# Start of a one-core adaLN block: conditions loaded from ScalarE's queue, first loads in two transfers each, 10 warm-up products in place of 14

**Profiler page.** How to read it: one execution, slowest core, us unless ns; L and a number is a source line. 1 busy time by engine, 2 the same in 40 slices (tenths; PEclk the granted TensorE clock), 3 DMA queues, 4 the chain that set the end, 5 groups by cost and what they waited for, 6 DMA issues and landing times.

```text
span 264.2 us, 3669 instructions
## 1 busy us (share of the span) xinstructions
PE 250.9 (95%) x1306; PEld 185.3 (70%) x1306; DVE 113.4 (43%) x392; ACT 77.0 (29%) x149; POOL 104.2 (39%) x93
## 2 busy tenths in 40 slices
PE   7899989999999999999999999999999999999950
PEld 2467867999989997667668567667577676586640
DVE  2599989999898542212212122212122122131220
ACT  4164777773423222221120221120221301212100
POOL 1111428610234466506714608707418508034060
PEclk9999999999999999999999999999999999999995
DMA  6997999999942374603631604613606605114132
GB/s 212 370 414 250 340 417 417 378 383 407 330 110 31 42 162 97 138 27 29 154 60 20 129 32 47 155 41 40 142 3 70 170 0 56 48 7 53 20 40 27
DMA packets 22477, 38.74 MB, mean 147 GB/s; under 512 B 4276, under 2 KB 17972, under 8 KB 21304
## 3 DMA queue, kind: packets, MB, share of 16 engines
q0 software_dynamic: 7808, 13.23, 27.5%
q1 hardware_dynamic: 14648, 25.25, 26.4%
HBM read 26.85 MB, written 11.61 MB: 146 GB/s over the span
## 4 chain that ended last, share of the span: by engine, by line
PE 80%; DVE 6%; ACT 4%; POOL 2%; DMA 2%; issue 2%; SPq 0%; POOLq 0%; DVEq 0%; ACTq 0%
PE bank L903 37%; PE bank L928 18%; PE bank L940 5%; PE bank L747 3%; PE bank L890 3%; PE bank L915 3%; DMA wmod<-wmod_in 2%; PE bank L725 2%; PE bank L761 2%; POOL out L511 2%; PE bank L767 2%; PE bank L716 1%; PE bank L789 1%; DVE xhat_late L1238 1%; PE bank L733 1%
## 5 line engine op out<-in xcount | busy, mean ns | idle before, releaser
L903 PE MATMUL bank<-work,experts 128*128 128x128 f32 (+1 forms) x512 | 116.4, 381 | 0.0
L903 PEld LDWEIGHTS bank<-work,experts 128*128 128x128 f32 x512 | 77.1, 191 | 29.3 <-ACT work L659 0.3
L511 POOL DMA_INDIRECT out<-xhat_late,row_to x28 | 43.9, 1566 | 78.6 <-DVE xhat_late L1329 72.8
L928 PE MATMUL bank<-experts,x 128*128 128x256 f32 x192 | 42.8, 379 | 0.0
L928 PEld LDWEIGHTS bank<-experts,x 128*128 128x128 f32 x192 | 36.2, 190 | 5.6
L680 ACT ACTIVATE first_slot_hots<-bank 128x384 f32<-128x384 f32 (+1 forms) x22 | 11.4, 519 | 50.6 <-PE bank L903 45.6
L680 ACT ACTIVATE stateT<-bank 128x384 f32<-128x384 f32 (+1 forms) x22 | 11.4, 519 | 50.4 <-PE bank L903 45.3
L511 POOL DMA_INDIRECT out<-x,row_to x8 | 13.4, 1679 | 31.7 <-DVE x L1329 19.1
L1323 DVE TENSOR_TENSOR x<-stateT,bank 128x384 f32<-128x384 f32 x16 | 8.9, 555 | 35.6 <-PE bank L903 33.5
L1323 DVE TENSOR_TENSOR x<-first_slot_hots,bank 128x384 f32<-128x384 f32 x16 | 8.9, 554 | 34.9 <-PE bank L903 34.9
L499 POOL DMA_INDIRECT wmod<-h_gb_comb_rows,row_from x15 | 14.6, 971 | 4.6 <-issue 4.6
(11 more groups left out here) (185 smaller groups left out, 275.1 us busy)
## 6 DMA issues: line engine op xcount, KB each, us to landing
experts<-w_in SPq DMA_DIRECT2D x8, 1024.0 KB, 11.6
experts<-w_in SPq DMA_DIRECT2D x8, 512.0 KB, 11.7
out<-x SPq DMA_DIRECT2D x4, 512.0 KB, 11.2
h_gb_comb_rows<-mod_all SPq DMA_DIRECT2D x4, 512.0 KB, 17.5
wmod<-wmod_in SPq DMA_DIRECT2D x2, 768.0 KB, 5.6
mod_all<-mod_rows SPq DMA_DIRECT2D x1, 1536.0 KB, 7.5
x<-x_in SPq DMA_DIRECT2D x2, 512.0 KB, 5.4
x<-x_in SPq DMA_DIRECT2D x1, 1024.0 KB, 9.2
```

Source lines behind the costliest of these rows:

```text
L511: pool.indirect_dma_start(out, bass.IndirectOffsetOnAxis(ap=row_to[:, c:c + 1], axis=0), y_of_tile(s), None, compute_op=ALU.add)\
L903: last = pe.matmul(ps[st % 2][:, n * u.width:(n + 1) * u.width], w[:, c0:c0 + P], rowsT[u.number % 2][:, k * u.width:(k + 1) * u.width], s ...
L928: last = pe.matmul(y_ps[s % 2][:, 0:D], actT(u)[:, k * u.width + t * P:k * u.width + (t + 1) * P], w[:, c0:c0 + D], start=(k == 0), stop=( ...
```

**Timings so far.**

- time, median of 3: 266.01 us
- the profiled execution's own time: 265.91 us
- its span: 264.2 us
- TensorE matmul busy: 250.9 us (95%)
- VectorE busy: 113.4 us (43%)
- ScalarE busy: 77.0 us (29%)
- GpSimd busy: 104.2 us (39%)
- mean DMA rate: 147 GB/s
- chain that ended last, by engine: PE 80%, DVE 6%, ACT 4%, POOL 2%, DMA 2%, issue 2%

**Computes.**

```python
# x: (4, 512, 256); c: (4, 256); wmod: (256, 6 * 256)
mod = (silu(c) @ wmod).reshape(4, 6, 1, -1)
sa, ca, ga, sb, cb, gb = (mod[:, n] for n in range(6))
ga = (2 * (ga >= 0) - 1) * maximum(abs(ga), 0.25)
gb = (2 * (gb >= 0) - 1) * maximum(abs(gb), 0.25)
h = layernorm(x) * (1 + ca) + sa
state = tanh(einsum('bsd,nd->bsn', h, B))
x = x + ga * (einsum('bsn,dn->bsd', state, C) + D * h)
h = layernorm(x) * (1 + cb) + sb
# 8 experts, the best two of each token by the router's logits, gated and summed
x = x + gb * moe(h, gate_w, w1, w2, w3)
```

**Patch.** The load of the conditions is issued from ScalarE's queue, not from SyncE's. Batch 0's rows come in two transfers of two tiles (256 KB) each, with a semaphore each; VectorE's statistics wait for the first before tile 0 and for the second before tile 2. The first half of the modulation's weights comes in two transfers by columns: columns 0 to 511 of each 128-row chunk (512 KB), and columns 512 to 767 (256 KB). TensorE's modulation products wait for them one by one. TensorE makes 10 warm-up products.

```diff
-            sp.dma_start(cond[:, :], cond_in).then_inc(cond_loaded, 16)
-            sp.dma_start(tiles(x, 0, 1), x_rows(x_in, 0, 1)).then_inc(x_first_loaded, 16)
-            sp.dma_start(wmod[:, 0:half], wmod_in[:, 0:half]).then_inc(wmod_a_loaded, 16)
+            for n in range(2):
+                j = n * PB // 2
+                sp.dma_start(by_tile(x[:, j * D:(j + PB // 2) * D]),
+                             x_in[j * P:(j + PB // 2) * P, :].rearrange("(j p) d -> p j d", p=P)).then_inc(x_first_loaded[n], 16)
+            for n, (c0, c1) in enumerate(((0, 2 * D), (2 * D, MROW))):
+                sp.dma_start(wmod[:, 0:half].rearrange("p (k c) -> p k c", c=MROW)[:, :, c0:c1],
+                             wmod_in[:, 0:half].rearrange("p (k c) -> p k c", c=MROW)[:, :, c0:c1])\
+                    .then_inc(wmod_a_loaded[n], 16)
...
         @block.scalar
         def _(act):
+            act.dma_start(cond[:, :], cond_in).then_inc(cond_loaded, 16)
             act.wait_ge(cond_loaded, 16)
...
-            def mod_rows(ps, half):
-
-                for n, (col0, width) in enumerate(((0, 512), (512, 256))):
+            def mod_rows(ps, half, parts=(0, 1)):
+
+                for n in parts:
+                    col0, width = ((0, 512), (512, 256))[n]
...
             pe.wait_ge(warm_set, 1)
-            keep_warm(14)
+            keep_warm(10)
             pe.wait_ge(cond_done, 1)
-            pe.wait_ge(wmod_a_loaded, 16)
-            mod_rows(row_a_ps, 0).then_inc(row_a_ready, 1)
+            pe.wait_ge(wmod_a_loaded[0], 16)
+            mod_rows(row_a_ps, 0, (0,))
+            pe.wait_ge(wmod_a_loaded[1], 16)
+            mod_rows(row_a_ps, 0, (1,)).then_inc(row_a_ready, 1)
...
             def statistics(b):
 
                 for q in range(PB):
+                    if b == 0 and q % 2 == 0:
+                        dve.wait_ge(x_first_loaded[q // 2], 16)
                     last = dve.bn_stats(stats[:, q * 6:(q + 1) * 6], x_tile(b, q))
...
-            dve.wait_ge(x_first_loaded, 16)
             statistics(0)
             normalize(0)
```

More of the change, by code:

```diff
@@ L277, in build @@
         cond_loaded = sem("cond_loaded")
-        x_first_loaded = sem("x_batch0_loaded")
+        x_first_loaded = [sem(f"x_batch0_half{n}_loaded") for n in range(2)]
         x_second_loaded = sem("x_batch1_loaded")
@@ L281, in build @@
         small_loaded = sem("small_weights_loaded")
-        wmod_a_loaded = sem("wmod_a_loaded")
+        wmod_a_loaded = [sem(f"wmod_a_part{n}_loaded") for n in range(2)]
         wmod_b_loaded = sem("wmod_b_loaded")
```

**Predicted.** The prediction took the first loads to bound the kernel's start, which shortens by the smaller of the weights' and rows' gains, each 0.7 to 1.1 us. Sum: 266.0 less 0.9 is 265.1 us, range 264.2 to 266.3.

**Effect.** New time over old: 1.0048, so close to no change.

The changed kernel takes 267.72 us (median of 22 executions, 265.6 to 269.8), the kernel before 266.09 us (22, 265.56 to 267.85), the ratio is 1.0048 (95% interval 1.003 to 1.0067): slower by half a per cent, where 265.1 us was predicted. The ratio goes by means, with one slow execution of the 22 left out; the medians alone give 1.006. The profiled execution took 268.02 us over a span of 266.3 us, 2.1 us more than the span of before.

A forecast was written before the change was run, and what follows sets the result against it.

The forecast's parts named there:

- The pause of about 0.9 us is no longer than the 1.04 of before, through which the clock stayed.: TensorE between warm-up and modulation products: ten products end near 5.4 us, weights come near 6.3, so the fast clock holds.
- the rise at 5.0 us: TensorE's warm-up: the clock goes from 1.2 to 2.4 GHz at about 5.0 us, just before ten products end near 5.4.
- The rival named in the prediction: Start: modulation products run slow, twice 2.74 us; some 3 us lost against 1 gained, about 268 us; over 1% slower: 0.04.
- The stream may start 0.4 us earlier: SyncE's queue at the start: without the conditions' issue, 0.39 us, the weights' stream may start some 0.4 us earlier.
- Rows: gain 0.7 to 1.1: VectorE on batch 0: only the second half's statistics, 0.7 of 1.41 us, follow the last byte; stream may be 0.4 earlier.
- 256 KB take about 0.7 us at 381 GB/s: Modulation weights' load: first products need 512 KB in place of 768, saving about 0.7 us; the rest lands during the products.
- Everything later moves up with the start: After the start: a fixed order of compute on the chain, with no load in it, shifts by the start's whole gain.

**Why the prediction was wrong.**

The prediction was 265.1 us, 0.9 less than before; measured were 267.72 against 266.09, a ratio of 1.0048 (1.003 to 1.0067). **The main cause is the warm-up, cut from 14 products to 10.** With fourteen put back in the changed kernel the ratio was 1.0002 (0.9975 to 1.0029); with ten in the kernel before and no other edit it was 1.0045 (1.0012 to 1.0078). The loads of the change, all three parts together, gave nothing that the runs can measure, where 0.9 us (a ratio of 0.9966, outside the interval with fourteen) was expected of them. The changed kernel's own trace does not show the main cause: its modulation products ran at the fast clock, and its 2.1 us are a later landing and a fall of the clock at 34 us. What shows it is the two comparisons over many executions, and the trace of the ten-product kernel before.

- **"The pause of about 0.9 us is no longer than the 1.04 of before, through which the clock stayed."** This is the step that failed. It took the weights to come near 6.3 us. The pause was 2.08 us in the changed kernel's trace, whose first weights came at 7.70, and 2.40 us with ten products in the kernel before, whose weights came at 7.32 us, near the old time of 7.16. In the second trace the granted clock fell to 0.50 (1.2 GHz) as the pause ended, and the modulation products took 4.44 us instead of 2.74: 1.70 us on the chain. The four products cut had run inside time that TensorE had to wait anyway: fourteen end at 6.26 us. In four of the five traces with fourteen products the clock held through a pause of 0.54 to 1.63 us; in the fifth, with the rows' split alone, the pause was 3.40 us and it fell.
- **The clock was read from a single trace.** The prediction took the rise at 5.0 us for a fixed date. The record of the granted clock puts it at 4.91 us in the kernel before, at 6.39 in the changed kernel, 0.64 us behind its last warm-up product, and at 4.22 with ten products in the kernel before, though the warm-up starts at 1.30 us in all of them. The products agree: ten took 4.45 us in the changed kernel, every one at the slow clock, and 3.76 in the other. The Trainium skill ("TensorE: Matmul & The Clock Gate", Part 1, on the HAM clock gate) says that the monitor's window runs freely and does not restart with the kernel, so that the point of the rise varies between runs; that it varies, the traces show. A warm-up that ends just behind the rise of one execution ends ahead of it in another.
- **How the loss is spread.** The mean granted clock of an execution shows stretches of 0.50 once the clock has risen, but not the slow start: it reads 1.00 through warm-up products that demonstrably ran slow. It also counts a fall behind the last product, at 257.5 us in the trace of before, which costs nothing, so it does not count falls exactly: the changed kernel's trace with one fall on the chain and that of the ten-product kernel before with two both read 0.980. The kernel before with a clock of 0.986 or more took 265.72 to 266.10 us in fourteen executions out of fourteen; of the changed kernel's twelve at 0.984 or more eleven took 266.94 us and longer. With fourteen products put back eight of nine such took 265.45 to 266.65. That the eleven lost their time to modulation products ahead of the rise fits these numbers, but none of them was the execution traced, so it is argued and not seen.
- **The rival named in the prediction**, that the rise is missed or the clock falls back in the pause, at 268 us and a chance of 0.04 for over 1%, was the right mechanism. Its price per execution (1.7 us where it was traced) was put at 3 us, with 1 us of gain against it that did not come, and its likelihood was far too low. That 268 us lies near the measured 267.72 is partly luck: two errors of the sum cancel.
- **"The stream may start 0.4 us earlier" by the conditions' move: borne out by one trace.** With that part alone the weights landed at 6.67 us, 0.49 earlier, and the kernel took 265.62 against 265.96 us, a ratio of 0.9973 (0.9947 to 1.0), which does not rule out no gain.
- **"Rows: gain 0.7 to 1.1": too small, and worth nothing.** They were normalised 1.49 us earlier, for their halves landed at 3.61 and 4.27 us and no longer together at 5.10, but the weights set the start.
- **"256 KB take about 0.7 us at 381 GB/s": the second failed step.** The forecast let the loads keep the rate of before. The last 256 KB did land 0.66 us after the first 512 in the changed kernel's trace, and 0.88 us after them with fourteen products put back, but all of the stream was slower. With the rows in two transfers alone the transfers ran at 155 and 166 GB/s from 4 to 6 us (before 413 and 381), the weights landed at 9.54 us, and the kernel took 271.19 us (ratio 1.0177, 1.0128 to 1.0225). With the weights in two transfers as well, and the conditions moved, the rates were still 141 and 241 GB/s in the changed kernel's trace, where the weights landed at 7.70 (first 512 KB) and 8.36 us (the rest); with fourteen warm-up products at 6.76 and 7.64. With the weights joined again behind the split rows, and the conditions moved, it was 269.45 us with fourteen products (1.0136, 1.0097 to 1.0175) and 269.92 with ten. So the rows' split is a large loss and the weights' split wins most of it back, from 1.0136 to 1.0002 with fourteen products; what the conditions' move wins is too small to tell. Together zero.
- **"Everything later moves up with the start": right.** In the changed kernel's trace the start's 0.54 us and a clock fall at 34 us, 1.53 us, add up to 2.07 of 2.1 us. In nine of 23 executions of the kernel before, time and mean clock point to such a fall as well.

**What to carry to other kernels.**

Do not size a warm-up to end where one trace shows the clock's rise: let it run until the first real operand is due, since products in time that the engine waits anyway are free, and judge it over many executions. (More than fourteen products were not tried here.) Test each part of a change to the loads alone: here one part cost 1.8%, another won most of that back, and the sum looked like no effect. A transfer split in two may slow the one behind it, so look at the rate of the stretch after it, not only at the time when its own first half lands.

**What the runs showed that was not expected.**

- The loads ran at 155 to 196 GB/s between 4 and 7 us when batch 0's rows, ahead of the 768 KB of weights, were two transfers of 256 KB, and at 334 to 413 when they were one of 512 KB; the weights' landing moved from 7.16 to 9.54 us. Besides the number of transfers only the weights' issue differed, 0.50 us later. The cause is open.
- The same loads landed all of the weights at 8.36 us in one trace and at 7.64 in another, against 6.67 to 7.32 in the three traces with the rows in one transfer.
- Executions of one kernel differ in steps of some 1.5 us that go with the granted clock: 265.72 to 266.10 us at 0.986 and more, 267.15 to 267.92 at 0.980 to 0.981. In two traces, of the changed kernel and of the ten-product kernel before, such a step is a stretch of 0.50 from 34 or 35 us on, in which four products took 3.5 us instead of 2.0. A median over few executions can move by such a step alone.
- The clock rose at 4.2 to 6.4 us in the eight traces, though each warm-up began at 1.30 us.
- The granted clock reads 1.00 while the warm-up runs at half speed. The spacing of its products, some 0.43 us and then 0.21, shows the rise.
